# Order of the projections in a turn of linear attention: keys, queries of group 0, values

## The chip, the cores and the metric

The kernel runs on one core of one Trainium2 chip. The metric is the device time of one execution in microseconds (us); the kernel before is given as the median of three runs. The engines are named as the profile names them: PE (matrix products; PEld is its weight load), DVE (vector engine), ACT (scalar engine), POOL (GpSimd) and SP (issues DMAs here).

## The reference, cut to what matters

The input `x` has 1024 rows of 256 values. Four residual blocks follow each other, each behind a layer norm: linear attention, a mixture of experts, softmax attention, and the same mixture of experts again.

```
x = x + linear_attention(layernorm(x))     # the change lies here
x = x + experts(layernorm(x))
x = x + softmax_attention(layernorm(x))
x = x + experts(layernorm(x))
```

Linear attention has 16 query heads and 4 key/value heads of width 128, four query heads to a group:

```
q = rope(x @ wq.T); k = rope(x @ wk.T); v = x @ wv.T      # 16, 4 and 4 heads of 128
for each chunk:
    scores = (q_i @ k_i.T) * diag                 # decayed causal mask
    o      = scores @ v_i + (q_i * q_dec) @ kv
    kv     = blk * kv + (k_i * k_dec).T @ v_i
y = o @ wo.T
```

## The kernel before, in words

The kernel cuts the 1024 rows into 8 chunks of 128. Its first part goes through the chunks in turns: turn n does the linear attention of chunk n (argument `lin`), the expert block of chunk n−1 (`moe`) and the norm of chunk n+1 (`norm`). Turn 0 has no experts, and turn 7 (`LAST`) needs no state update. After the eight turns come the softmax attention, the last expert chunk of the first set, and the second set of experts, in an order written out by hand in `order_text`; the change doesn't touch that.

Each engine has its own program. The function `step1` in each of them issues the pieces of a turn in order, and the engines wait for each other by semaphores that count up.

On PE a turn begins with projections of 512 columns: keys and values (`keys_values`), then the queries of groups 0 and 1 (`queries`). Each is six matmuls (`project_parts`, lines 951 to 953): the weights and the normalized rows are split into a high and a low part, and three products are made for each half of the 256 input values. Then PE transposes the keys (`turn_keys`, line 1000) and the norm for the experts (line 940), projects the queries of group 2, transposes the queries of group 0 (`turn_queries`, line 1007), makes the update of the state of group 0 (`state_sums`, line 1023) and its scores (line 1015). The other groups follow, with expert matmuls between them; attention to values and state is in lines 1032 and 1034, the output projection in line 1045.

What the other engines do with the projections:

- DVE rotates the keys (`turn_k`) and the queries (`turn_q`): two instructions each (lines 1329 and 1330), which read the projection from its bank and write `rot_s` and `rot_c`. In turns with experts its order is keys, queries of group 0, `normalize` for the experts (line 1321), queries of group 1.
- POOL adds the two halves: for the keys into `k_rot` (line 562), for the queries into `q_rot` (line 571), and multiplies the queries by their decay (line 574). Its order is keys, then groups 0, 1, 2.
- ACT copies the values to `v_sb` (line 737), multiplies them by the decay of each head of group 0 into `v_dec` (line 749, four instructions), copies the transposed keys (`kT`, line 756), decays for group 1, casts the transposed norm of the experts (`moe_xnT`, line 710), and copies the transposed queries of group 0 (`qT`, line 730).

The results of PE go through five of the eight PSUM banks in turn. The list `order` names them in the order in which PE takes them; the place in the list modulo 5 is the bank (`LIN`), and `take` waits until the result that stood in that bank five places before has been read (`lin_reader`). The list has 25 names, so that the first places of a turn wait for the last ones of the turn before:

```python
order = ["k", "v", "q0", "q1", "kT", "q2", "qT0", "D0", "S0", "qT1", "o0", "D1", "S1", "q3", "qT2", "o1",
         "D2", "S2", "xT", "qT3", "o2", "D3", "S3", "y", "o3"]
LIN = {name: j % 5 for j, name in enumerate(order)}
```

Of the kernel before, what the change touches and what calls it, by code (L numbers as in the profile page):

```python
# [61 lines left out]
def hybrid_block(nc, x, wqT, wkvT, woT, router_w, expert_w, out_w, qkvbT, wobT, qkv_b, expert_b, out_b, wob_b,  # L62
# [8 lines left out]
    def early(name, shape, dt):  # L71
        return region.enter_context(nc.sbuf_tensor(name, shape, dt))
# [4 lines left out]
    with ctx:  # L77
# [67 lines left out]
        kT = early("kT", [P, HKV, P], F32)  # L145
# [303 lines left out]
        def is_known(n, c):  # L449

            return isinstance(n, int) and n == c
# [9 lines left out]
        def swapped(a):  # L461

            h = a.shape[-1] // 2
            if len(a.shape) == 3:
# [1 line left out]
            return a.rearrange("p a h (t e) -> p a h t e", e=h)[:, :, :, ::-1, :]  # L466


        order = ["k", "v", "q0", "q1", "kT", "q2", "qT0", "D0", "S0", "qT1", "o0", "D1", "S1", "q3", "qT2", "o1",
                 "D2", "S2", "xT", "qT3", "o2", "D3", "S3", "y", "o3"]  # L470
        SS = 6
        GS = 3
# [8 lines left out]
        def lin_reader(name, n):  # L481

            if name == "xT":
                return LA.s_xnT, min(n + 2, NC) if isinstance(n, int) else n + 2
            if name in ("k", "v", "kT", "y"):
                return {"k": k_turned, "v": v_ready, "kT": kT_ready, "y": lin_res}[name], n + 1
            s = {"q": q_turned, "qT": qT_ready, "S": prob_ready, "D": state_ready, "o": oT_ready}[name[:-1]]
            return s, HKV * n + int(name[-1]) + 1
# [3 lines left out]
        def wait(eng, signal, value):  # L492

            if not isinstance(value, int) or value > 0:
                eng.wait_ge(signal, value)
# [440 lines left out]
        def _(pe):  # L936
# [11 lines left out]
            def project_parts(ps, L, high, low):  # L948

                for k in range(KD):  # L950
                    pe.matmul(ps, L.xnT[:, k, :], high[:, k, :], start=(k == 0), stop=False)  # L951
                    pe.matmul(ps, L.xnT[:, k, :], low[:, k, :], start=False, stop=False)  # L952
                    last = pe.matmul(ps, L.xnT_low[:, k, :], high[:, k, :], start=False, stop=(k == KD - 1))  # L953
                return last

            def take(name, n):

                j = order.index(name)
                if j >= 5 and order[j - 5][0] == "D" and is_known(n, LAST):
                    j -= 5  # L960
                if j >= 5:
                    pe.wait_ge(*lin_reader(order[j - 5], n))
                elif order[j - 5] == "y":
                    wait(pe, lin_res, n)
                else:

                    wait(pe, lin_reader(order[j - 5], n)[0], HKV * n)
                return bank[LIN[name]]
# [9 lines left out]
            def queries(n, g):  # L978
                ps = take(f"q{g}", n)
                if is_known(n, 0):  # L980
                    pe.wait_ge(w_split, g + 3)
                cols = slice(g * W, (g + 1) * W)
                project_parts(ps[:], LA, wq_high[:, :, cols], wq_low[:, :, cols]).then_inc(q_projected, 1)

            def keys_values(n):
                pe.wait_ge(LA.s_xnT, n + 1)
                if is_known(n, 0):
                    pe.wait_ge(w_split, 1)
                ps = take("k", n)
                project_parts(ps[:], LA, wkv_high[:, :, 0:W], wkv_low[:, :, 0:W]).then_inc(k_projected, 1)  # L990
                ps = take("v", n)
                if is_known(n, 0):
                    pe.wait_ge(w_split, 2)
                project_parts(ps[:], LA, wkv_high[:, :, W:2 * W], wkv_low[:, :, W:2 * W]).then_inc(v_projected, 1)

            def turn_keys(n):
                ps = take("kT", n)
                pe.wait_ge(k_roped, n + 1)
                for g in range(HKV):
                    last = pe.transpose(ps[:, g * P:(g + 1) * P], k_rot[:, g * DH:(g + 1) * DH], ident[:])  # L1000
                last.then_inc(kT_done, 1)

            def turn_queries(n, g):
                ps = take(f"qT{g}", n)
                pe.wait_ge(q_roped, HKV * n + g + 1)
                for h in range(GR):
                    last = pe.transpose(ps[:, h * P:(h + 1) * P], q_rot[:, g % 2, h * DH:(h + 1) * DH], ident[:])  # L1007
                last.then_inc(qT_done, 1)

            def scores(n, g):  # L1010

                ps = take(f"S{g}", n)
                pe.wait_ge(qT_ready, HKV * n + g + 1)
                pe.wait_ge(kT_ready, n + 1)
                pe.matmul(ps[:], kT[:, g, :], qT[:, g % 2, :], start=True, stop=True).then_inc(scored, 1)  # L1015

            def state_sums(n, g):

                if is_known(n, LAST):
                    return  # L1020
                ps = take(f"D{g}", n)
                pe.wait_ge(v_decayed, HKV * n + g + 1)
                pe.matmul(ps[:], k_rot[:, g * DH:(g + 1) * DH], v_dec[:, g % 2, :],  # L1023
                          start=True, stop=True).then_inc(state_added, 1)
# [24 lines left out]
            def moe_norm(n):  # L1049

                wait(pe, mixT_ready, n)
                transpose_norm(n, LF, bank[5])

            def route(n, logits_at):
                pe.wait_ge(LF.s_xnT, n + 1)
                if is_known(n, 0):
                    pe.wait_ge(expert_split, 5)
                for k in range(KD):
                    pe.matmul(logits_at, LF.xnT[:, k, :], router_parts[:, k, :], start=(k == 0), stop=False)
                    last = pe.matmul(logits_at[:, 0:E], LF.xnT_low[:, k, :], router_parts[:, k, 0:E], start=False, stop=(k == KD - 1))  # L1060
                last.then_inc(logit_done, 1)
# [5 lines left out]
            def early_expert(n, j):  # L1067
                if j == 0:

                    wait(pe, expert_read, 4 * n)  # L1070
                if j == 2:

                    pe.wait_ge(logit_read, n + 1)
                if j == 3:
                    pe.wait_ge(expert_read, 4 * n + 1)
                expert(n, j, bank[X_BANK[j]])
# [17 lines left out]
            def step1(norm, lin, moe):  # L1094
                if lin is not None:
                    keys_values(lin)
                    queries(lin, 0)
                    queries(lin, 1)
                    turn_keys(lin)
                if moe is not None:  # L1100
                    moe_norm(moe)
                if lin is not None:
                    queries(lin, 2)
                    turn_queries(lin, 0)
                    state_sums(lin, 0)
                    scores(lin, 0)
                if moe is not None:

                    wait(pe, moe_res, moe)
                    route(moe, bank[6][:, 0:2 * E])  # L1110
                    early_expert(moe, 0)
                if lin is not None:
                    turn_queries(lin, 1)
                    attend(lin, 0)
                if moe is not None:
                    early_expert(moe, 1)
                if lin is not None:
                    state_sums(lin, 1)
                    scores(lin, 1)
                    queries(lin, 3)  # L1120
                    turn_queries(lin, 2)
                    attend(lin, 1)
                if moe is not None:
                    early_expert(moe, 2)
                if lin is not None:
                    state_sums(lin, 2)
                    scores(lin, 2)
                if norm is not None:
                    lin_norm(norm)
                if lin is not None:  # L1130
                    turn_queries(lin, 3)
                    attend(lin, 2)
                if moe is not None:
                    early_expert(moe, 3)
                if lin is not None:
                    state_sums(lin, 3)
                    scores(lin, 3)
                    lin_project(lin, 0, 2)
                    attend(lin, 3)
                    lin_project(lin, 2, 3)  # L1140
                if moe is not None:
                    turn_mixed(moe, bank[5])
                if lin is not None:
                    lin_project(lin, 3, 4)
                if moe is not None:
                    moe_project(moe, bank[6][:, 0:D])

            linear_chunks(pe, step1)

            def take_home(kind, n):  # L1150
# [579 lines left out]
```

## Time and profile before

| what | value |
|---|---|
| median of 3 runs | 599.08 us (598.95 to 599.25) |
| the profiled execution | 598.05 us |
| its span, first to last instruction | 596.3 us |
| PE busy | 545.8 us, 92% |
| DVE, ACT, POOL busy | 379.5, 282.1, 228.4 us |

The span is what the profile's rows cover. The time from the start of one row to its end is in the second column of a timeline; a bracket behind a row gives how long the engine was idle before it and which instruction ended that. Matmuls overlap their neighbours, so the sum of their durations is more than the time that they take.

### The profile page before, as it was taken

The numbers are of one execution on the slowest core, as the hardware profiler recorded it, in microseconds if no ns is written. First come the engines' busy times: TensorE is split into PE (matmuls) and PEld (weight loads), VectorE is DVE, ScalarE is ACT, GpSimd is POOL, SyncE is SP. The second block draws the span as 40 slices with busy tenths as digits, with TensorE's granted clock in tenths as the row PEclk, the third lists the DMA queues.
The fourth block names the chain that finished last, engine by engine and source line by source line (L and its number), as shares of the span: only waits on it lengthen the run. The fifth ranks groups of instructions, "written<-read, shape, count | busy, mean of one in ns | idle before, by whom it ended". The sixth has DMA issues, their size and how long they took to land.

```text
span 596.3 us, 9285 instructions
## 1 busy us (share of the span) xinstructions
PE 545.8 (92%) x3032; PEld 365.4 (61%) x3032; DVE 379.5 (64%) x858; ACT 282.1 (47%) x532; POOL 228.4 (38%) x367
## 2 busy tenths in 40 slices
PE   4789999999999999999998799999889899999995
PEld 3457676686776776866767466555434334557873
DVE  4666556646556465465543577896967757359986
ACT  3553514424335145143131376676436576874553
POOL 1715407216145072162350775333113023135562
PEclk9999999999999999999999799999969989999997
DMA  7930000000000000000031000000000000000000
GB/s 247 408 152 1 1 0 2 0 1 1 2 1 0 1 1 2 1 1 2 0 96 33 14 2 2 2 3 3 2 2 2 2 1 2 2 1 10 19 19 27
DMA packets 8143, 15.90 MB, mean 27 GB/s; under 512 B 1568, under 2 KB 5280, under 8 KB 7584
## 3 DMA queue, kind: packets, MB, share of 16 engines
q1 hardware_dynamic: 8096, 15.31, 7.4%
q8 instruction: 25, 0.41, 0.3%
q14 instruction: 22, 0.18, 0.1%
HBM read 14.12 MB, written 1.05 MB: 25 GB/s over the span
## 4 chain that ended last, share of the span: by engine, by line
PE 63%; DVE 11%; issue 7%; POOL 7%; ACT 5%; DMA 4%; SPq 4%; DVEq 0%; POOLq 0%; ACTq 0%
PE banks L1045 9%; PE banks L951 6%; PE banks L953 6%; PE banks L952 6%; PE banks L1032 5%; PE banks L1015 5%; PE banks L1034 4%; PE banks L1023 4%; DVE max_part L1566 4%; PE banks L1246 4%; PE banks L1226 3%; PE banks L945 3%; PE banks L1007 2%; PE banks L1202 2%; SPq L535 2%
## 5 line engine op out<-in xcount | busy, mean ns | idle before, releaser
L1566 DVE TENSOR_REDUCE max_part<-banks 128x2 f32<-128x256 f32 (+2 forms) x96 | 86.7, 953 | 22.2 <-PE banks L1212 15.0
L884 ACT ACTIVATE exps<-banks 128x1024 f32<-128x1024 f32 (+1 forms) x80 | 71.6, 941 | 30.6 <-PE banks L1226 28.1
L778 ACT ACTIVATE gelus<-biased 128x512 f32<-128x512 f32 x64 | 40.1, 630 | 57.9 <-DVE biased L1422 50.1
L1045 PE MATMUL banks<-wo_sb,oT 128*128 128x256 f32 x256 | 59.0, 379 | 0.0
L951 PE MATMUL banks<-expert_high,moe_xnT 128*128 128x512 f32 x128 | 55.0, 430 | 0.0
L571 POOL TENSOR_TENSOR q_rot<-rot_c,rot_s 128x512 f32<-128x512 f32 x32 | 43.0, 1343 | 31.1 <-DVE rot_c L1330 29.5
L1045 PEld LDWEIGHTS banks<-wo_sb,oT 128*128 128x128 f32 x256 | 47.6, 190 | 9.7 <-issue 4.3
L666 POOL TENSOR_SCALAR_AFFINE_SELECT exps<-exps 128x256 f32<-128x256 f32 (+1 forms) x48 | 23.5, 495 | 77.8 <-ACT exps L884 77.8
L1422 DVE TENSOR_TENSOR biased<-banks,expert_bias 128x512 f32<-128x512 f32 x64 | 43.0, 684 | 16.0 <-PE banks L953 13.4
L953 PE MATMUL banks<-expert_high,moe_xnT_low 128*128 128x512 f32 x128 | 50.3, 393 | 0.0
L1383 DVE SCALAR_TENSOR_TENSOR state<-state,banks 128x128 f32<-128x128 f32 x112 | 24.7, 282 | 40.2 <-PE banks L1034 37.9
L952 PE MATMUL banks<-expert_low,moe_xnT 128*128 128x512 f32 x128 | 50.1, 391 | 0.0
L554 POOL TENSOR_SCALAR moe_var<-moe_mv 128x1 f32<-128x1 f32 x7 | 1.6, 226 | 120.7 <-DVE moe_mv L1316 120.7
L762 ACT COPY oT<-banks 128x512 f32<-128x512 f32 x32 | 18.8, 588 | 61.2 <-PE banks L1034 55.6
L1433 DVE SCALAR_TENSOR_TENSOR mixed<-gelus,gates,mixed 128x256 f32<-128x256 f32 x96 | 46.3, 535 | 2.0 <-ACT gelus L778 1.5
L1246 PE MATMUL banks<-exps,v_all 128*32 128x512 f32 (+3 forms) x384 | 42.5, 519 | 0.3
L1226 PE MATMUL banks<-qT_all,kT_all 64*128 64x512 f32 (+3 forms) x192 | 35.1, 426 | 8.3 <-DMA qT_all<-maxT 4.7
L1373 DVE TENSOR_TENSOR prob<-banks,intra_sb 128x512 f32<-128x512 f32 x32 | 22.1, 692 | 28.4 <-PE banks L1015 28.4
L1329 DVE TENSOR_TENSOR rot_s<-banks,sina_sb 128x512 f32<-128x512 f32 x40 | 27.5, 688 | 19.0 <-PE banks L953 19.0
L1226 PEld LDWEIGHTS banks<-qT_all,kT_all 64*128 64x128 f32 x192 | 16.6, 193 | 35.7 <-ACT exps L884 14.8
L1202 PE MATMUL banks<-kT_all,qT_all 64*128 64x128 f32 (+2 forms) x192 | 35.6, 411 | 2.6 <-DVE max_part L1566 0.9
L1034 PEld LDWEIGHTS banks<-qT,state 128*128 128x128 f32 x224 | 29.4, 192 | 13.4 <-issue 13.4
(158 smaller groups left out, 1172.2 us busy)
## 6 DMA issues: line engine op xcount, KB each, us to landing
wq_raw<-in_wqT SPq DMA_DIRECT2D x4, 512.0 KB, 8.9
expert_raw<-in_expert_w SPq DMA_DIRECT2D x1, 2048.0 KB, 13.0
wo_sb<-in_woT SPq DMA_DIRECT2D x1, 2048.0 KB, 17.5
wkv_raw<-in_wkvT SPq DMA_DIRECT2D x2, 512.0 KB, 5.7
intra_sb<-in_intra SPq DMA_DIRECT2D x1, 1024.0 KB, 9.4
expert_bias<-in_expert_b SPq DMA_DIRECT2D x1, 1024.0 KB, 13.6
qT_all<-maxT SPq DMA_DIRECT2D x64, 2.0 KB
out<-xs SPq DMA_DIRECT2D x8, 128.0 KB, 1.7
```

Source lines behind the costliest of these rows:

```text
L571: pool.tensor_tensor(q_rot[:, b, :], rot_c[:, slot, :], rot_s[:, slot, :], ALU.add).then_inc(q_added, 1)
L884: act.activation(exps[:, i % EXPS, :, 0:n * len(pairs)], home("score_exp", i)[:, :, 0:n * len(pairs)], ACT.Exp).then_inc(exp_done, 1)
L951: pe.matmul(ps, L.xnT[:, k, :], high[:, k, :], start=(k == 0), stop=False)
L952: pe.matmul(ps, L.xnT[:, k, :], low[:, k, :], start=False, stop=False)
L953: last = pe.matmul(ps, L.xnT_low[:, k, :], high[:, k, :], start=False, stop=(k == KD - 1))
L1034: last = pe.matmul(ps[:, h * P:(h + 1) * P], state[:, g * GR + h, :], qT[:, g % 2, h * P:(h + 1) * P], start=False, stop=(h == GR - 1))
L1045: last = pe.matmul(bank[LIN["y"]][:, 0:D], oT[:, h, :], wo_sb[:, h, :], start=(h == 0), stop=(h == H - 1))
L1202: last = pe.matmul(ps[:, h, at:at + n], qT_all[rows, pair, t * P:(t + 1) * P], kT_all[rows, pair, k0:k0 + n], start=(at == 0), stop=not di ...
L1226: last = pe.matmul(ps[:, h, c * n:(c + 1) * n], kT_all[rows, pair, kb * P:(kb + 1) * P], qT_all[rows, pair, q0:q0 + n], start=True, stop=True)
L1246: last = pe.matmul(bank[7][32 * h:32 * h + 32, q0 - f * W:q0 - f * W + n], v_all[:, kb, v0:v0 + 32], exps[:, i % EXPS, h % 2, c * n:(c + 1 ...
L1433: dve.scalar_tensor_tensor(out=mixed[:, e % 2, :], in0=gelus[:, e % 4, :], scalar=gates[:, e:e + 1], in1=mixed[:, e % 2, :], op0=ALU.mult, ...
L1566: last = dve.tensor_reduce(max_part[:, u, :, k, t % TILES], scores[:, :, at:at + n], AX.X, ALU.max)
```

## The change

In turns 1 to 7 PE issues the projection of the queries of group 0 between that of the keys and that of the values. In turn 0 the order of instructions stays keys, values, queries of group 0. In the list `order` the names `q0` and `v` change places for all turns, and so the two results change banks.

```diff
-        order = ["k", "v", "q0", "q1", "kT", "q2", "qT0", "D0", "S0", "qT1", "o0", "D1", "S1", "q3", "qT2", "o1",
+        order = ["k", "q0", "v", "q1", "kT", "q2", "qT0", "D0", "S0", "qT1", "o0", "D1", "S1", "q3", "qT2", "o1",
                  "D2", "S2", "xT", "qT3", "o2", "D3", "S3", "y", "o3"]
...
                 ps = take("k", n)
                 project_parts(ps[:], LA, wkv_high[:, :, 0:W], wkv_low[:, :, 0:W]).then_inc(k_projected, 1)
+                if not is_known(n, 0):
+                    queries(n, 0)
                 ps = take("v", n)
                 if is_known(n, 0):
                     pe.wait_ge(w_split, 2)
...
             def step1(norm, lin, moe):
                 if lin is not None:
                     keys_values(lin)
-                    queries(lin, 0)
+                    if is_known(lin, 0):
+                        queries(lin, 0)
                     queries(lin, 1)
                     turn_keys(lin)
```

## Rows read from the trace of the kernel before

**Rows 1.** The page: busy time by engine.

```profile
PE 545.8 (92%) x3032; PEld 365.4 (61%) x3032; DVE 379.5 (64%) x858; ACT 282.1 (47%) x532; POOL 228.4 (38%) x367
```

**Rows 2.** Busy time by stretch, turns 3 and 7: stretch, length, engines, granted clock.

```profile
127.70:167.90 40.20, 39.57 (x184) 29.13 (x183) 22.52 (x58) 14.89 (x35) 15.48 (x21) 1.00 0.00 1
...
288.70:327.00 38.30, 36.03 (x173) 27.14 (x171) 18.51 (x40) 9.67 (x18) 14.72 (x20) 1.00 0.18 48
```

**Rows 3.** Waits of PE, 47.5 to 327 us: total, times, longest.

```profile
PE banks L1007 <- POOL q_rot L574: 3.3, 7, 0.5
PE banks L1032 <- issue: 1.4, 7, 0.4
```

**Rows 4.** Timeline of PE, turn 3: start, duration, instruction.

```profile
130.17 0.39 PE L953 MATMUL banks<-wkv_high,lin_xnT_low 128*128 128x512 f32 x1
...
131.57 0.39 PE L953 MATMUL banks<-wq_high,lin_xnT_low 128*128 128x512 f32 x1
...
135.17 0.40 PE L953 MATMUL banks<-wq_high,lin_xnT_low 128*128 128x512 f32 x1
136.02 0.63 PE L1007 MATMUL banks<-ident,q_rot 128*128 128x128 f32 x4 [0.46 <-POOL q_rot L574]
136.49 1.02 PE L1023 MATMUL banks<-v_dec,k_rot 128*128 128x512 f32 x2
...
139.90 0.39 PE L953 MATMUL banks<-expert_high,moe_xnT_low 128*128 128x512 f32 x1
140.13 0.60 PE L1007 MATMUL banks<-ident,q_rot 128*128 128x128 f32 x4
```

**Rows 5.** Timeline of DVE, turn 3.

```profile
129.81 0.68 DVE L1330 TENSOR_TENSOR rot_c<-banks,cosa_sb 128x512 f32<-128x512 f32 x1
132.00 0.69 DVE L1329 TENSOR_TENSOR rot_s<-banks,sina_sb 128x512 f32<-128x512 f32 x1 [1.51 <-PE banks L953]
132.61 0.68 DVE L1330 TENSOR_TENSOR rot_c<-banks,cosa_sb 128x512 f32<-128x512 f32 x1
133.20 0.41 DVE L1321 TENSOR_SCALAR moe_xn<-xs,moe_mv,moe_rstd 128x256 f32<-128x256 f32 x1
```

**Rows 6.** Timeline of POOL, turn 3.

```profile
130.57 1.29 POOL L562 TENSOR_TENSOR k_rot<-rot_c,rot_s 128x512 f32<-128x512 f32 x1 [0.67 <-DVE rot_c L1330]
133.37 1.39 POOL L571 TENSOR_TENSOR q_rot<-rot_c,rot_s 128x512 f32<-128x512 f32 x1 [1.51 <-DVE rot_c L1330]
134.84 1.04 POOL L574 TENSOR_TENSOR q_rot<-q_rot,qdec_sb 128x512 f32<-128x512 f32 x1
```

**Rows 7.** Timeline of ACT, turn 3.

```profile
130.60 0.59 ACT L737 COPY v_sb<-banks 128x512 f32<-128x512 f32 x1 [5.01 <-PE banks L953]
131.22 1.28 ACT L749 ACTIVATE v_dec<-v_sb,vdec_sb 128x128 f32<-128x128 f32 x4
133.83 0.59 ACT L756 COPY kT<-banks 128x512 f32<-128x512 f32 x1 [1.33 <-PE banks L1000]
...
135.50 0.35 ACT L710 CAST moe_xnT<-banks 128x256 fp32r<-128x256 f32 x1
136.69 0.59 ACT L730 COPY qT<-banks 128x512 f32<-128x512 f32 x1 [0.83 <-PE banks L1007]
```

**Rows 8.** Timeline of PE, turns 1 and 7, the first transposes of queries.

```profile
55.66 0.63 PE L1007 MATMUL banks<-ident,q_rot 128*128 128x128 f32 x4 [0.52 <-POOL q_rot L574]
...
296.97 0.63 PE L1007 MATMUL banks<-ident,q_rot 128*128 128x128 f32 x4 [0.45 <-POOL q_rot L574]
```

**Rows 9.** Timelines of DVE and POOL, turn 0.

```profile
15.00 1.22 DVE L1357 TENSOR_TENSOR wq_low<-wq_raw,wq_high 128x1024 fp32r<-128x1024 f32 x1
...
15.16 2.21 POOL L562 TENSOR_TENSOR k_rot<-rot_c,rot_s 128x512 f32<-128x512 f32 x1 [10.38 <-DVE rot_c L1330]
```

**Rows 10.** Busy time by stretch of 3 us, softmax attention; columns as in rows 2.

```profile
432.00:435.00 3.00, 1.55 (x9) 0.74 (x7) 2.90 (x6) 0.34 (x2) 0.00 (x0) 1.00 0.00 0
...
438.00:441.00 3.00, 3.00 (x14) 1.71 (x13) 1.51 (x4) 0.58 (x1) 0.00 (x0) 0.50 0.02 6
```

## The prediction

> **What bounds the kernel now.** I read the page's shares first: PE is busy 92% of the span and no other engine over 64%, so the question is where PE waits [rows 1]. Next the stretches by turn. The change touches the linear attention, eight turns, of which turns 1 to 7 get the new order. A middle turn takes 40.2 us with PE busy 39.57 us of it; the last takes 38.3 us [rows 2]. So a turn is PE's own work plus about 0.63 us of idle, and the granted clock is 1.00 throughout: no gain can come from a better clock here. Third, PE's waits over turns 1 to 7 name nearly all that idle: 3.3 us in 7 waits, one per turn, at the transposes of the queries of group 0 (line 1007), released by POOL's multiply of `q_rot` (line 574); 1.4 us in 7 waits at line 1032, which the change doesn't reach [rows 3].
>
> Then one turn on PE in order of time [rows 4]. The values' last matmul starts at 130.17 and ends 0.39 later, 130.56; the queries of group 0 end at 131.57 + 0.39 = 131.96; the queries of group 2 end at 135.17 + 0.40 = 135.57; the transposes start only at 136.02, after 0.46 idle. The reader should see that PE had nothing else to do in that gap: the next instruction in its queue was the waiting one.
>
> Back from there [rows 5, 6]: the multiply (134.84, 1.04) ended at 135.88, its add started at 133.37 after 1.51 us in which POOL waited for DVE, and DVE's rotation of the keys ended at 130.49 and that of the queries started at 132.00, after 1.51 us in which DVE waited for PE. So the late link is the projection itself: DVE stood idle while PE projected values that only ACT reads.
>
> **The change, part by part.** No instruction is added or removed; in turns 1 to 7 the six matmuls of the queries and the six of the values change places.
>
> *The queries come earlier.* One projection's place is 131.96 − 130.56 = 1.40 us. In the turn shown, the queries would end at 130.56, and DVE starts 0.04 later as it does now (131.96 to 132.00). DVE ends the keys at 130.49, so it is free. It rotates from 130.60 to about 131.89 (its two instructions now run from 132.00 to 132.61 + 0.68 = 133.29) [rows 5]. POOL adds the keys from 130.57 to 131.86 first [rows 6]; that add now runs beside the rotation, so POOL is just free when the rotation ends. Add and multiply take 133.37 to 135.88, 2.51 us, from the rotation's end at 133.29 plus 0.08: they would end at 131.97 + 2.51 = 134.48. PE comes for them at 135.57: 1.09 us of slack instead of a wait.
>
> *What PE gains.* Per turn the idle 0.46, and with it the refilling after a stall: the stalled transposes take 0.63 from their start to their end (136.02 to 136.65), whereas a group that nobody delayed, at 140.13, lasts 0.60 but starts while the matmul of 139.90 runs until 140.29, so that it adds 0.44 [rows 4]. Together idle + 0.19. The idle runs from 0.52 in turn 1 to 0.45 in turn 7 [rows 8], 3.3 in all [rows 3]: 3.3 + 7 × 0.19 = 4.6 us.
>
> *Can POOL use the slack up?* The bounds come from rows. The nearest is its add at 1.29 to 1.39 us; the farthest, in turn 0, is 2.21 us, when DVE's split of weights, which reads two SBUF operands, ran beside it [rows 6, 9]. With 2.21 instead of 1.39 the multiply would end 0.82 later, at 135.30, still before 135.57. At both ends this costs nothing; I take 1.39.
>
> That slow row bears on a rule that speaks against the change, which makes POOL work while DVE works: the Trainium skill, page "GPSIMD Engine Reference", section "Specifications", says that GpSimd shares its SBUF interfaces with VectorE and contends with DVE instructions that have two SBUF inputs or run in a two-port mode. The trace agrees (2.21 against 1.29 us), and by that rule the sum would stay 4.6 us as long as the add is under 2.48 us.
>
> *The values come later.* Here is the price, on ACT [rows 7]. Copying the values starts at 130.60 now, and would at 132.00, 1.40 later. Behind it in ACT's queue stand the four decays of group 0, the copy of `kT`, the decays of group 1, the copy of `moe_xnT` and the copy of `qT`, for which PE waits in scores. ACT idles 1.33 us ahead of the `kT` copy and 0.83 ahead of the `qT` copy. The decays would run from 132.62 to 133.90, and the `kT` copy, at 133.83 now, would slip by at most 0.11; the later idle takes that. The `moe_xnT` cast would still end near 135.9, and PE's transposes now end at 135.57 + 0.44 = 136.01, so `qT` starts at 136.05 and ends by 136.64. PE's state sums cover that: now they end at 136.49 + 1.02 = 137.51, 0.86 after the transposes [rows 4], so they would end at 136.87. Without this cover the full 1.40 would go through (a rival below). The first user of the values themselves is that state sum, at 136.0; the decays it reads are done at 133.9, 2.1 us ahead.
>
> *Banks and queues.* A bank belongs to a place in the order, so the second projection still waits for the read of D3 and the third for that of S3 of the turn before, whichever it is. D0 now waits for the values' copy (132.6) instead of the rotated queries, qT0 for the rotation (131.9); PE reaches both near 136. No load moves, and SP's queue is not passed. The normalization for the experts stands behind the rotation on DVE (133.20 now [rows 5]) and comes some 1.3 us earlier, which nobody awaits. Turn 0 keeps its order of instructions; only its banks are exchanged.
>
> *What is late next.* The queries of group 1 rotate when projected, near 133.4, unmoved, and POOL is free at 134.5, so they too are ready long before their transposes. The wait at line 1032 follows the scores and moves with them: it stays. The soft attention and the second set of experts start when the linear part ends, so 4.6 us pass through to the end.
>
> **Sum.** The profiled execution took 598.05 us, of which its span is 596.3. 598.05 − 4.6 = 593.45. The median of the runs shown, 599.08, is 1.03 above that execution; by the same amount above, 594.5 us (0.77% faster).
>
> **Rivals.**
> *ACT slips (slower).* If the idle ahead of the `kT` copy covered nothing, ACT's whole queue would move by 1.40 us: the `moe_xnT` cast from 135.50 to 136.90, ending 137.25, the `qT` copy behind it until 137.84, and PE's scores would start near 137.9. Now the state sums in front of them end at 137.51, so each of turns 1 to 6 would be 0.4 us longer than it is; turn 7 has no decays and would still gain 0.64. That is 6 × 0.4 − 0.64 = 1.8 us more, about 600.9. It decides where the `qT` copy starts: from 136.69 on, its start of now and 0.64 after the new one, the turn gains nothing, and beyond that it loses. For it speaks that the 1.33 us of idle is 0.07 less than the shift; against it, that 0.07 is far from 0.64. 4%.
>
> *Something hides it (no change).* If another wait on PE stood directly behind the removed one, the 0.46 would reappear there. The candidate is the scores' wait for `qT`; the rows give it 0.2 us of room. Also if DVE or POOL did not start earlier. Time 598 to 599.5. 6%.
>
> *The clock of the later part.* In the soft attention PE has sparse stretches: busy 1.55 us of 3 at 432, then granted 0.50 at 438 while fully busy [rows 10]. That is the lower level, 1.2 GHz, against 2.4. Moving everything by 4.6 us can shift such a drop. One row of 3.00 us full at 0.50 is 1.5 us lost; a drop of three such rows, which I take as the size, is worth 4.5 us, so the time would be about 590 without it, and 599 with one more. For a loss over 0.2% it takes some four rows more. The three runs agree within 0.3 us, which speaks for drops that stay with the work. 11%, split evenly.
>
> Beside it: the Trainium skill, "TensorE: Matmul & The Clock Gate", section "What's actually happening", says the clock is set by how busy PE has been of late; the drop after the sparse row at 432 agrees.
>
> **How the numbers follow.** The forecast has 79%: 593 to 596, from 1.5 us of unsteadiness in the later stages either way (one row at the lower level). For the 80% range I take 591.8 to 597.2, which cuts most of the clock's two ends and the other rivals. A change of 0.2%, about 1.2 us, is what a measurement of this kernel can tell. Faster: the forecast's 79, the clock's better half 5 and a small part of the rest, 3: 87%. Same: 8%. Slower: ACT's slip and the clock's worse end: 5%.
>
> **What would show it.** Right: in turns 1 to 7 no idle at line 1007 from POOL; DVE's wait of 1.51 us ahead of the queries gone; ACT's wait ahead of `v_sb` longer by 1.4 and the one ahead of the `kT` copy near nothing; turns 0.65 us shorter (39.55 in the middle); the stage after the linear part as long as before. Wrong: idle at lines 1015 or 1023 behind ACT, POOL's adds over 2.4 us beside DVE, or a changed length of the part after the last turn.

## The result, and the profile after

The changed kernel took 591.76 us (median of 5 runs, 591.13 to 593.26) against 599.25 us for the kernel before; the ratio is 0.9894 (95% interval 0.9859 to 0.993). Forecast were 594.5 us, a range of 591.8 to 597.2, and a gain of 4.6 us; this series shows 7.5, and its median lies 0.04 below the range. The profiled execution took 593.26 us, its span 591.5. A ratio is estimated from the fast executions alone (those within 1.5% of the fastest of their kernel) and is not the quotient of the medians, which count all of them.

One execution differs from the next by some us in the first loads and in the later part, as the experiments show; so what the change itself does is read from the turns. First the stretches of turns 3 and 7 (columns as in [rows 2]).

```profile
124.68:164.06 39.38, 39.20 (x184) 29.22 (x183) 22.83 (x58) 14.71 (x35) 15.55 (x21) 1.00 0.00 1
282.48:319.70 37.22, 36.06 (x174) 27.54 (x172) 17.79 (x39) 9.66 (x18) 14.58 (x19) 1.00 0.16 50
```

Turn 3 is now 39.38 us where it was 40.2 [rows 2], with PE busy 39.20: 0.18 us of idle is left where there were 0.63. (The ends of the stretches of turn 7 are not cut alike, so its lengths are compared in the table below.) The waits of PE from 46 to 325 us after the change:

```profile
PE banks L940 <- ACT soft_xn L903: 5.2, 1, 5.2
PE banks L1034 <- issue: 1.4, 7, 0.4
PE banks L1017 <- issue: 0.7, 1, 0.7
```

The 3.3 us ahead of the transposes of queries [rows 3] are gone; the 1.4 us ahead of the attention (line 1032 before, 1034 now) are unchanged; PE's line numbers from 1000 on are now 2 higher, DVE's 3. The 5.2 us lie behind the last turn. The 0.7 us at the scores is turn 7's, and was there before as well (0.72 us at line 1015).

PE in turn 3, the last matmuls of the queries of group 0, the values, and the queries of group 2, and what follows each (compare [rows 4]):

```profile
127.43 0.39 PE L953 MATMUL banks<-wq_high,lin_xnT_low 128*128 128x512 f32 x1
...
128.83 0.39 PE L953 MATMUL banks<-wkv_high,lin_xnT_low 128*128 128x512 f32 x1
...
130.46 0.60 PE L1002 MATMUL banks<-ident,k_rot 128*128 128x128 f32 x4
130.90 0.38 PE L940 MATMUL banks<-ident,moe_xn 128*128 128x128 f32 x2
...
132.28 0.39 PE L953 MATMUL banks<-wq_high,lin_xnT_low 128*128 128x512 f32 x1
132.51 0.60 PE L1009 MATMUL banks<-ident,q_rot 128*128 128x128 f32 x4
132.94 1.02 PE L1025 MATMUL banks<-v_dec,k_rot 128*128 128x512 f32 x2
```

The transposes at 132.51 begin while the matmul of 132.28 still runs, as an undelayed group does. From the start of the last matmul of group 2 to that of the state update it is 132.94 − 132.28 = 0.66 us, where it was 136.49 − 135.17 = 1.32 [rows 4]: 0.66 less in this turn. DVE, POOL and ACT in the same turn (compare [rows 5, 6, 7]):

```profile
127.86 0.69 DVE L1332 TENSOR_TENSOR rot_s<-banks,sina_sb 128x512 f32<-128x512 f32 x1
128.47 0.68 DVE L1333 TENSOR_TENSOR rot_c<-banks,cosa_sb 128x512 f32<-128x512 f32 x1
129.06 0.41 DVE L1324 TENSOR_SCALAR moe_xn<-xs,moe_mv,moe_rstd 128x256 f32<-128x256 f32 x1
```

```profile
127.83 1.29 POOL L562 TENSOR_TENSOR k_rot<-rot_c,rot_s 128x512 f32<-128x512 f32 x1 [0.67 <-DVE rot_c L1333]
129.23 1.40 POOL L571 TENSOR_TENSOR q_rot<-rot_c,rot_s 128x512 f32<-128x512 f32 x1
130.71 1.04 POOL L574 TENSOR_TENSOR q_rot<-q_rot,qdec_sb 128x512 f32<-128x512 f32 x1
```

```profile
129.26 0.59 ACT L737 COPY v_sb<-banks 128x512 f32<-128x512 f32 x1 [6.41 <-PE banks L953]
129.88 1.28 ACT L749 ACTIVATE v_dec<-v_sb,vdec_sb 128x128 f32<-128x128 f32 x4
131.10 0.59 ACT L756 COPY kT<-banks 128x512 f32<-128x512 f32 x1
131.58 1.28 ACT L749 ACTIVATE v_dec<-v_sb,vdec_sb 128x128 f32<-128x128 f32 x4
132.76 0.35 ACT L710 CAST moe_xnT<-banks 128x256 fp32r<-128x256 f32 x1
133.14 0.58 ACT L730 COPY qT<-banks 128x512 f32<-128x512 f32 x1
```

DVE's wait of 1.51 us is gone. POOL's multiply ends at 131.75, PE's projection at 132.67: 0.92 us of slack, counted as the forecast counted it (the transposes themselves start at 132.51, 0.76 after POOL). ACT waits for the values 6.41 us instead of 5.01, exactly the 1.40 of one projection, and then runs without a pause up to the copy of `qT`: both of its later idle times are used up, and nothing is late.

### The profile page after: what moved, and what is told of

Its sections match the earlier page's. It is cut to its first block, busy times and chain, and to the rows that moved or that the text cites. A ratio compares the mean times of both kernels' runs of the same rounds, so it can differ in the third digit from the quotient of the medians.

```text
span 591.5 us, 9285 instructions
## 1 busy us (share of the span) xinstructions
PE 545.3 (92%) x3032; PEld 367.3 (62%) x3032; DVE 381.2 (64%) x858; ACT 280.6 (47%) x532; POOL 228.7 (39%) x367
## 4 chain that ended last, share of the span: by engine, by line
PE 69%; DVE 10%; issue 5%; ACT 5%; DMA 4%; POOL 4%; SPq 3%; DVEq 0%; POOLq 0%; ACTq 0%
PE banks L1047 9%; PE banks L951 7%; PE banks L953 7%; PE banks L952 7%; PE banks L1034 5%; PE banks L1017 5%; PE banks L1036 4%; PE banks L1025 4%; DVE max_part L1569 4%; PE banks L1249 4%; PE banks L945 3%; PE banks L1229 3%; PE banks L1205 3%; PE banks L1009 2%; ACT exps L884 2%
## 5 line engine op out<-in xcount | busy, mean ns | idle before, releaser
L1205 PE MATMUL banks<-kT_all,qT_all 64*128 64x128 f32 (+2 forms) x192 | 37.1, 428 | 2.6 <-DVE max_part L1569 0.9
```

Source lines behind the costliest of these rows:

```text
L1205: last = pe.matmul(ps[:, h, at:at + n], qT_all[rows, pair, t * P:(t + 1) * P], kT_all[rows, pair, k0:k0 + n], start=(at == 0), stop=not di ...
```

## Experiments

The table cuts each profiled execution in three: the start of turn 1 (its first matmul of the keys), turns 1 to 7 (from there to the first matmul of the last turn's expert output), and the rest up to the last work of PE. The middle turn is turn 3, from its first matmul of the keys to that of turn 4. All in us, from the timeline of PE; the ratio is that of the timed runs against the kernel before beside them.

| kernel | start | turns 1 to 7 | middle turn | rest | median | ratio (95% interval) |
|---|---|---|---|---|---|---|
| before | 47.04 | 278.23 | 40.16 | 268.48 | 599.25 | 1 |
| changed | 45.90 | 272.73 | 39.38 | 270.33 | 591.76 | 0.9894 (0.9859 to 0.993) |
| changed, again | 46.92 | 272.77 | 39.42 | 266.09 | 591.86 | 0.9919 (0.9881 to 0.9957) |
| changed, third | 46.12 | 272.76 | 39.38 | 268.72 | 592.23 | 0.9935 (0.9899 to 0.997) |
| banks alone | 45.81 | 278.25 | 40.18 | 269.25 | 597.25 | 0.9979 (0.9949 to 1.0009) |
| new order in three turns | 45.73 | 275.85 | 39.41 / 40.16 | 270.98 | 596.88 | 0.9979 (0.9938 to 1.0019) |
| norm first | 46.33 | 277.57 | 40.08 | 270.29 | 598.01 | 0.9979 (0.9941 to 1.0018) |
| before, extra decays | 45.63 | 278.25 | 40.16 | 268.81 | 598.95 | 1.0008 (0.9971 to 1.0044) |
| changed, extra decays | 46.16 | 278.59 | 40.37 | 268.59 | 598.16 | 1.0003 (0.9968 to 1.0037) |
| norm held back | 45.69 | 279.87 | 40.44 | 270.55 | 601.54 | 1.0058 (1.0027 to 1.0089) |
| expert split in halves | 45.82 | 273.49 | 39.61 | 270.83 | 593.72 | 0.992 (0.9885 to 0.9955) |
| router first | 46.62 | 271.75 | 39.28 | 266.90 | 590.30 | 0.9891 (0.9851 to 0.9931) |
| router first, one matmul ahead | 46.97 | 270.64 | 39.20 | 268.19 | 591.05 | 0.9894 (0.9845 to 0.9944) |

Read it by columns. Turns 1 to 7 repeat within 0.05 us for the same work. The start varies by 1.4 us and the rest by 4.9, and neither follows the change. The kernel before, timed beside the experiments, had medians of 597.41 to 597.58, not the 599.25 of the first series, from which the expected totals of the first four runs start; so a run's total is compared with the kernel before beside it.

**The changed kernel again, twice.** 

> The changed kernel once more, beside the kernels of this series. Theory A (PE loses two waits in each of turns 1 to 7, 0.65 us at the transposes of the queries and 0.14 us at the transposes of the experts' norm, 5.5 us in all; the rest of the first measurement, about 2 us, is the first loads and the clock of the later part, which differ from run to run): 593 to 594.5 here, with turns of 39.4 us. Theory B (all 7.5 us come from the new order): 591.8 again, with a start of turn 1 that is earlier by 1 us than before in each trace.

> The changed kernel once more, beside the two others for comparison: turns of 39.4 us, 272.7 us for turns 1 to 7, and a total that differs from the earlier ones by the start and the later part alone.

Turns of 39.4 us, 272.77 and 272.76 for turns 1 to 7: 5.5 us less than before, and medians 5.55 and 5.35 us under the kernel before beside them. Theory A is right about the turns and wrong about the total: 591.86, theory B's number, instead of 593 to 594.5. Theory B fails on the start, which at 46.92 is 0.12 earlier than before and not 1. The other 2 us of the first series are not in the turns, and they lie with the kernel before: its median was 599.25 there and 597.41 to 597.58 later, while the changed kernel's three medians lie within 0.5 us. Between the first two profiles, 598.05 and 593.26 us, the start is 1.14 earlier and the rest 1.85 longer, which with the 5.5 makes up the 4.8 us between them. In the rest the clock moves. Three stretches, first the changed kernel's first profile, then its second (seventh number: granted clock):

```profile
410.00:420.00 10.00, 8.47 (x57) 3.54 (x55) 9.66 (x16) 3.50 (x5) 1.26 (x3) 0.72 0.01 2
420.00:430.00 10.00, 9.23 (x68) 4.68 (x68) 5.05 (x6) 3.89 (x6) 1.65 (x3) 0.59 0.00 1
430.00:440.00 10.00, 7.66 (x47) 4.14 (x47) 8.60 (x15) 2.81 (x6) 0.22 (x1) 0.83 0.01 2
```

```profile
410.00:420.00 10.00, 8.17 (x74) 3.85 (x73) 9.85 (x15) 3.97 (x7) 1.26 (x3) 1.00 0.01 2
420.00:430.00 10.00, 7.58 (x77) 3.78 (x75) 9.50 (x16) 3.96 (x6) 1.65 (x3) 1.00 0.00 1
430.00:440.00 10.00, 9.16 (x63) 4.25 (x61) 7.32 (x14) 5.90 (x8) 2.47 (x5) 0.83 0.01 2
```

The same program fell to a mean of 0.59 in one execution, after PE had been busy 2.12 of the 3.00 us from 411 to 414, and kept 1.00 there in the other, whose rest was 4.2 us shorter. Over the thirteen profiles the rest goes with the time that PE spent at the lower of its two clock levels (granted clock 0.50, 1.2 GHz) between the last turn and the last 15 us of the execution. That was 13.6 us where the rest was shortest (266.09) and 30.7 where it was longest (270.98); in the first profiles of the two kernels it was 20.4 before and 27.3 after the change.

**The banks alone.** 

> Only the list is changed, so that queries and values exchange their banks; PE still projects keys, values, queries. Theory A: no change, 599 to 599.6, middle turns of 40.2 us, idle of 0.46 us ahead of the first transposes of queries as before. Rival (the exchange of banks frees a bank earlier, turn 0 included): 1 to 2 us faster.

```diff
-        order = ["k", "v", "q0", "q1", ...
+        order = ["k", "q0", "v", "q1", ...
```

No change: 278.25 us in turns 1 to 7. Its wait stands as before:

```profile
PE banks L1007 <- POOL q_rot L574: 3.3, 7, 0.5
```

The exchange of banks, in turn 0 too, does nothing.

**The new order in three turns.** 

> The new order in turns 1, 2 and 3 alone; turns 4 to 7 project keys, values, queries, with exchanged banks. Theory A: those three turns take 39.4 us and the others 40.2 (37.6 for the last), 3 x 0.79 = 2.4 us faster than before. Theory B: 3/7 of 7.5, 3.2 us faster. If what is gained in a turn is lost in the next, the fourth turn would be longer than 40.2 us and the total unchanged.

```diff
-                if not is_known(n, 0):
+                if n in (1, 2, 3):
                     queries(n, 0)
...
-                    if is_known(lin, 0):
+                    if lin not in (1, 2, 3):
                         queries(lin, 0)
```

Turns 1 to 3 took 39.38, 39.36 and 39.41 us, turns 4 and 5 40.16 and 40.17: 2.4 us less in all, as theory A says, and the fourth turn gives nothing back. The total can't tell 2.4 from 3.2 (ratio 0.9979, interval over 1); the turns can.

**The norm first, in the kernel before.** 

> The kernel before, with DVE's normalization for the experts ahead of the rotation of the queries of group 0, in the 1.5 us in which DVE waits for PE. The wait of 0.14 us at the transposes of the norm goes. Theory A: the queries are still ready at the same time, so the 0.14 comes back as a longer idle ahead of their transposes, 0.6 instead of 0.46 us; turns stay 40.2 us and the time 599 to 599.6. Rival (the norm's wait costs by itself): idle 0.46 as before, 7 x 0.14 = 1.0 us faster.

```diff
+                    if moe is not None:
+                        normalize(moe, moe, LF)
                     turn_q(lin, 0)
...
-                if moe is not None:
-                    normalize(moe, moe, LF)
```

This bears on what the forecast had missed. In the kernel before, PE's transposes of the experts' norm stood behind the keys' at a distance that tells of a wait; the trace of before, and then the one of this experiment:

```profile
133.20 0.60 PE L1000 MATMUL banks<-ident,k_rot 128*128 128x128 f32 x4
133.75 0.41 PE L940 MATMUL banks<-ident,moe_xn 128*128 128x128 f32 x2
```

```profile
132.27 0.60 PE L1000 MATMUL banks<-ident,k_rot 128*128 128x128 f32 x4
132.71 0.38 PE L940 MATMUL banks<-ident,moe_xn 128*128 128x128 f32 x2
...
135.00 0.63 PE L1007 MATMUL banks<-ident,q_rot 128*128 128x128 f32 x4 [0.53 <-POOL q_rot L574]
```

From the start of the keys' transposes to the end of the norm's it is 133.75 + 0.41 − 133.20 = 0.96 us before and 132.71 + 0.38 − 132.27 = 0.82 here, 0.14 less; in the changed kernel it is 130.90 + 0.38 − 130.46 = 0.82 too. Before, the norm itself ended at 133.20 + 0.41 = 133.61 [rows 5], 0.14 ahead of its transposes; in the changed kernel it ends 1.4 us ahead of them. The wait is no idle in the rows, since the keys' transposes last until 133.80; the profile's sums of waits don't name it. Here it came back as idle ahead of the queries, 0.53 instead of 0.46, but only half of it: turns took 40.08 us, 0.1 less than theory A's 40.2, and turns 1 to 7 are 0.66 us shorter, between theory A's nothing and the rival's 1.0. The missing part is POOL's: its add of the queries took 1.30 us instead of 1.39, and that of the keys 1.39 instead of 1.29. Whichever add the normalization runs beside is 0.1 us longer.

```profile
129.64 1.39 POOL L562 TENSOR_TENSOR k_rot<-rot_c,rot_s 128x512 f32<-128x512 f32 x1 [0.67 <-DVE rot_c L1330]
132.44 1.30 POOL L571 TENSOR_TENSOR q_rot<-rot_c,rot_s 128x512 f32<-128x512 f32 x1 [1.41 <-DVE rot_c L1330]
```

**The norm held back, in the changed kernel.** 

> The changed kernel, with DVE's normalization for the experts held back until the queries of group 1 are projected, which is 0.2 us later than it stood before the change. Theory (the norm's transposes waited 0.14 us in the kernel before, and the new order took that wait away too): the wait comes back with about 0.3 us, turns 1 to 7 take 39.7 us, 2.3 us more than the changed kernel; POOL's add of the queries takes 1.28 us instead of 1.39, as the normalization no longer runs beside it. Rival (PE doesn't depend on the norm): turns of 39.4 us.

```diff
                 if moe is not None:
+                    dve.wait_ge(q_projected, HKV * lin + 2)
                     normalize(moe, moe, LF)
```

The direction is the theory's, the size isn't: turns of 40.44 us, 1.06 longer instead of 0.3. The normalization itself became slow, and the transposes of the norm again start 0.15 us after its end (133.82 against 133.67). DVE, POOL and PE in turn 3, in that order:

```profile
132.55 1.12 DVE L1324 TENSOR_SCALAR moe_xn<-xs,moe_mv,moe_rstd 128x256 f32<-128x256 f32 x1 [1.51 <-PE banks L953]
...
131.12 1.29 POOL L571 TENSOR_TENSOR q_rot<-rot_c,rot_s 128x512 f32<-128x512 f32 x1
132.49 1.04 POOL L574 TENSOR_TENSOR q_rot<-q_rot,qdec_sb 128x512 f32<-128x512 f32 x1
...
133.82 0.41 PE L940 MATMUL banks<-ident,moe_xn 128*128 128x128 f32 x2 [0.87 <-DVE moe_xn L1324]
```

All seven executions of it, shortest, median and longest in ns:

```profile
L1324 DVE TENSOR_SCALAR moe_xn<-xs,moe_mv,moe_rstd x7: 1114/1125/1130, 51.7 to 294.4; 128x256 f32<-128x256 f32 x7
```

It started 0.06 us after POOL's multiply and ended 0.14 after it (132.55 + 1.12 against 132.49 + 1.04), in 1.12 us instead of 0.40, in all seven turns. POOL's add, which no longer shares its time with it, took 1.29 us, as expected. PE depends on the norm, then; and the norm's time went with what POOL was doing when it began. In the changed kernel it starts at 129.06, when POOL's add of the keys has 0.06 us left, and 0.17 ahead of the add of the queries.

**Four more decays on ACT, in both kernels.** 

> The kernel before, with four more products of values and decays on ACT in each of turns 1 to 6 and 7, ahead of those of group 0, written to a tile that nobody reads (1.28 us more in ACT's queue). The idle of 1.33 us ahead of the kT copy should swallow them. Theory (ACT has 1.3 us of cover in the old order): turns 1 to 6 stay at 40.2 us, and in turn 7 too nothing moves, as ACT idles 2.65 us there. Rival (ACT's queue already sets the time of the scores): turns up to 1.3 us longer.

> The same four products in the changed kernel. Theory: there the later values have used up ACT's idle, so the kT copy, the moe_xnT cast and the qT copy all move by about 1.2 us, the scores start some 0.8 us later than in the changed kernel, and turns 1 to 6 take about 40.2 us, which gives 4.8 us of the gain back; turn 7 has no decays of its own and loses nothing. Rival (ACT has cover left after the change): turns of 39.4 us as without the extra products.

```diff
...
+                if g == 0 and not is_known(n, 0):
+                    for h in range(GR):
+                        act.activation(spare[:, h * DH:(h + 1) * DH], v_sb[:, g, :], ACT.Copy,
+                                       scale=vdec_sb[:, h:h + 1])
                 for h in range(GR):
```

In the kernel before they cost nothing (278.25); in the changed one turns 1 to 6 are 0.97 us longer (40.37), where 0.8 was expected, and turns 1 to 7 lose 5.8 us, more than the whole gain. Turn 7, without decays of its own, loses nothing. The copies of `kT` of the two kernels, and PE's scores in the second:

```profile
132.41 0.59 ACT L761 COPY kT<-banks 128x512 f32<-128x512 f32 x1 [0.16 <-PE banks L1005]
```

```profile
134.43 0.57 ACT L761 COPY kT<-banks 128x512 f32<-128x512 f32 x1
134.90 1.28 ACT L754 ACTIVATE v_dec<-v_sb,vdec_sb 128x128 f32<-128x128 f32 x4
136.07 0.35 ACT L711 CAST moe_xnT<-banks 128x256 fp32r<-128x256 f32 x1
136.33 0.58 ACT L731 COPY qT<-banks 128x512 f32<-128x512 f32 x1
...
137.01 1.10 PE L1022 MATMUL banks<-qT,kT 128*128 128x512 f32 x2 [0.85 <-issue]
```

So the slower rival of the forecast was a real mechanism with its place right: the idle on ACT was the price of the change, and it was long enough. The extra decays take 133.26 − 132.07 = 1.19 us of ACT's time (their first row starts at 132.07, that of `v_dec` at 133.26), of which 0.97 reach PE: about 0.2 us of cover were left, the margin that the forecast gave the copy of `qT`.

**What is left on PE.** Three kernels start from the changed one and move work into its remaining waits. 

> The changed kernel, with the first three of the six matmuls of expert group 3 ahead of the attention of group 2, so that PE has work while DVE makes its probabilities. Theory: the idle of 0.17 us (0.39 in turn 7) goes and with it 0.24 us of refilling, 6 x 0.41 + 0.63 = 3.1 us faster than the changed kernel, turns of 39.0 us. Rival (the state update of group 3, which waits for DVE to advance group 2, is now covered by three matmuls instead of six and becomes the next wait): a new idle at line 1025 of up to 0.7 us, no gain or a loss.

```diff
...
                     turn_queries(lin, 3)
...
+                    half_expert(moe, 3, bank[X_BANK[3]], 0)
...
                     attend(lin, 2)
...
-                    early_expert(moe, 3)
+                    half_expert(moe, 3, bank[X_BANK[3]], 1).then_inc(expert_done, 1)
```

The rival came true: turns of 39.61 us, 0.2 longer than in the changed kernel (turn 7, without a state update, became 0.66 shorter). The 1.4 us ahead of the attention went, and a new wait came:

```profile
PE banks L1025 <- DVE state L1396: 2.4, 6, 0.7
```

> The changed kernel, with the router's small matmuls ahead of the scores of group 0, so that PE has 0.56 us of work while ACT copies qT. Theory: the scores no longer wait for that copy, which saves 0.1 us in turns 1 to 6 and 0.72 us of idle plus 0.24 of refilling in turn 7, 1.6 us in all. Rival (the router has to wait for the low part of the norm, which DVE writes at about the time PE gets there): a new idle at line 1061, no gain.

```diff
                     state_sums(lin, 0)
-                    scores(lin, 0)
...
                     route(moe, bank[6][:, 0:2 * E])
...
+                    scores(lin, 0)
...
                     early_expert(moe, 0)
```

Turns 1 to 7 take 271.75 us, 1.0 less than the changed kernel's 272.76, where 1.6 were expected: 0.4 us of idle stays at the scores of turn 7.

> The same, and one of the six matmuls of expert group 3 (three in turn 7, which has no state update) ahead of the attention of group 2. Theory: one matmul of 0.23 us covers the wait of 0.17 us for the probabilities, and the five that stay, 1.17 us, still cover DVE's advance of the state, which needs some 1.05: 6 x 0.41 + 0.63 = 3.1 us beyond the router's move, turns of 38.9 us, 4.7 us in all. Rival (five don't cover it either): a new idle at line 1025 as in the run that moved three.

```diff
...
+                ahead = 3 if is_known(lin, LAST) else 1
...
+                    part_expert(moe, 3, bank[X_BANK[3]], 0, ahead)
...
                     attend(lin, 2)
...
-                    early_expert(moe, 3)
+                    part_expert(moe, 3, bank[X_BANK[3]], ahead, 6).then_inc(expert_done, 1)
```

270.64 us, 2.1 less than the changed kernel instead of 4.7. The one matmul ahead takes 0.1 us off a turn, not 0.41, as the attention and the state update still come a little late: in turn 3 the attention's first two matmuls take 1.10 us from start to end and the state update 1.13, where undelayed pairs take 1.02. These two kernels are the shortest in the turns. Their medians, 590.30 and 591.05 against 592.23 for the changed kernel beside them, don't settle an order in whole time, as the intervals of the ratios overlap; both beat the kernel before.

## Why the prediction was right, and where it was off

- *The late link.* Right. DVE's wait for the queries went with the new place, and PE's 3.3 us with it; banks without order gave nothing, and three turns gave three turns' worth.
- *What PE gains.* Too small, by one term. Forecast 0.65 us a turn and 4.6 in all; measured 5.5 (278.23 less 272.73), 0.79 a turn. The term that was worked out came true: over the seven turns, the way from the last matmul of group 2 to the state update (in turn 7 to the scores) is 4.57 us shorter. The step that failed is the normalization for the experts, which the forecast moved 1.3 us earlier and put at nothing, as "nobody awaits" it. PE awaited it, in a place where the profile shows no idle: from the keys' transposes to the end of the norm's it was 0.90 to 0.97 us before and is 0.82 in every turn now, 0.96 less over the seven. Together that is 5.53, against the measured 5.50. Moving the norm alone, in the old order, gave 0.66 us, since half of its 0.14 a turn came back ahead of the queries; holding it back in the new order cost 1.06 a turn.
- *POOL's slack.* Right: 0.92 us left for PE, with an add of 1.40 us; forecast were 1.09, and PE now comes earlier by about the norm's 0.14. The contention was there, and small in this order: 0.1 us on the add beside which the normalization ran. With the norm held back until POOL was multiplying it was 0.72 us on the norm, 1.12 instead of 0.40. The Trainium skill, "GPSIMD Engine Reference", "Specifications", names two kinds of DVE instructions that contend with GpSimd for the shared SBUF interfaces: those with two SBUF inputs and those in a 2-port mode. The held-back norm agrees that the two contend; the norm reads one tensor, so it would be of the second kind, but no run here shows in which mode it ran.
- *The price on ACT.* Right: a shift of 1.40 us, swallowed by 1.33 us of idle and the overlap of neighbouring instructions. The extra decays show both that this cover existed and that all but some 0.2 us of it is now spent.
- *Passing through to the end.* Borne out by the two later series, 5.55 and 5.35 us in the medians for 5.5 in the turns. The forecast's sign for it was not met as it stands: the part after the last turn was to be as long as before, and the first profile shows 270.33 us against 268.48. These runs show no effect of the change there: the changed kernel had 266.09 and 268.72 in its other profiles.
- *The unsteady part and the total.* Wrong in one step: from three runs within 0.3 us the forecast took the drops of the clock to stay with the work. They differ between executions of one program (0.59 against 1.00 in the same stretch), and 31 executions of the kernel before beside the first experiments lie between 594.29 and 603.71 us. The forecast's 594.5 starts from the 599.08 of those three runs, some 1.6 us above the later medians of the same kernel. That and the 0.9 us of the norm are 2.5 of the 2.7 us by which it lies over the measured 591.76, and the larger of the two has nothing to do with the change. What decides which execution gets a lower clock in the later part was not settled.

## What to carry to other kernels

Where the busiest engine waits for something that it produced itself a few steps earlier, produce that first, and let the product wait whose reader has time; that time is read from the reader's queue, here 1.33 and 0.83 us of idle on ACT for a shift of 1.40. A wait that is shorter than the overlap of neighbouring instructions leaves no idle in the profile, here 0.14 us a turn: compare the distance of neighbours in a stalled and an unstalled group. Where whole times scatter, compare the stretches that the edit touches, which here repeat within 0.05 us.

## What the runs showed of the hardware

A normalization of 128x256 on DVE took 0.40 us when it began with POOL idle or 0.06 us before the end of a POOL add, and a POOL add that began 0.16 us after it took 0.1 us longer (1.39 against 1.29). It took 1.12 us itself when it began 0.06 us after a POOL multiply of 1.04 us, and ended 0.14 us after that multiply, in seven turns of seven. The one that began first kept its speed in both cases. The rotations on DVE, which read a bank and one tensor, took 0.68 us beside POOL's adds as they did without them. How the two share was not tried further.
